# Reordering a fused attention and FP4 feed-forward kernel, with two small tiles moved to PSUM

### Which function is being tuned?

```python
# x: (32, 256, 128); 64 heads of 64; FFN 352; blocks of 16
def attn(x):
    q = relu(heads(x @ Wq)) * SCALE; k = relu(heads(x @ Wk)); v = heads(x @ Wv)
    kv = einsum('bsid,bsjd->bsdj', k, v)
    out = einsum('bsid,bsdj->bsij', q, kv)
    norm = einsum('bsid,bsd->bsi', q, k.sum(axis=2))
    return (out / (norm[..., None] + EPS)).reshape(b, s, h * h) @ Wo + bo
def ffn(x):      # both operands of each linear are FP4-quantised in blocks of 16
    h = silu(fp4_linear(x, w_gate)) * fp4_linear(x, w_up)
    return fp4_linear(h, w_down)
x = layernorm(x + attn(x))
x = layernorm(x + ffn(x))
```

### What was edited?

It moves the first residual (r1) and the block maxima of x (the second half of xsc) from SBUF into the last 128 columns and eight more columns of the PSUM bank TB0. The transpose of the next tile's x, with its two copies, goes from between v and k to behind gate. On TensorE the transposes of h go behind the last k, and down behind the first part of q; the transpose of xq goes ahead of out group 1. On GpSimd the copy of q (`q_stay`) is one instruction instead of four, the bias add goes ahead of `x_back`, and `rstd_2` behind the second low part of o. The load of x_res is issued first in its turn.

```diff
@@ -55,7 +55,7 @@
 SB = 4
 NK = S // SB
 OR = 2
-STAYS = 4
+STAYS = 1
 EB = 4
 NE = HALF // EB
 NR = 4
@@ -155,7 +155,7 @@
         both = sb("both", [P, P])
         warm = sb("warm", [P, 1])
         consts = sb("consts", [P, 7])
-        r1, x1, xm, xq = (sb(v, [T, DIM]) for v in ("r1", "x1", "xm", "xq"))
+        x1, xm, xq = (sb(v, [T, DIM]) for v in ("x1", "xm", "xq"))
         xqT = sb("xqT", [P, T])
         xsc = sb("xsc", [T, 2, DIM // BLK])
         sig, h = (sb(v, [T, FFN]) for v in ("sig", "h"))
@@ -173,6 +173,8 @@
         DN = TB1[:, 3 * T:3 * T + DIM]
         H = TB1[:, 0:FFN]
         Y = TB0[:, 0:DIM]
+        XMAX = TB0[:, FFN:FFN + DIM // BLK]
+        R1 = TB0[:, 3 * T:3 * T + DIM]
 
         def slot_cols(u):
             k = 2 * SLOT[u]
@@ -293,6 +295,10 @@
                              qnat[e * 2:e * 2 + 64, l, par].rearrange("p k e s -> p k (e s)")).then_inc(s_qbd, 16)
 
             def iteration(t):
+                if t.mid:
+                    if t.back:
+                        sp.wait_ge(s_r1, t.b + 1)
+                    sp.dma_start(x_res[:, :], x_t[bass.ts(t.m, T), :]).then_inc(s_xres, 16)
                 if t.attend:
                     sp.wait_ge(s_qlo, (t.n * NC))
                     q_move(1, 0)
@@ -308,20 +314,16 @@
                     sp.wait_ge(s_read["v"], chunks)
                     move(v4[t.par], vsw, s_vswap, vm[0], 0)
                 if t.mid:
-                    if t.back:
-                        sp.wait_ge(s_r1, t.b + 1)
-                    sp.dma_start(x_res[:, :], x_t[bass.ts(t.m, T), :]).then_inc(s_xres, 16)
-                if t.mid:
                     move(o4[t.par], osw, s_oswap, om[1], 1)
                 if t.front:
                     move(v4[t.par], vsw, s_vswap, vm[1], 1)
                 if t.mid:
                     move(o4[t.par], osw, s_oswap, om[2], 2)
+                if t.front:
+                    move(v4[t.par], vsw, s_vswap, vm[2], 2)
                 if t.live(-2):
                     sp.wait_ge(s_xps, t.n + 2)
                     sp.dma_start(x_in[:, :], x_t[bass.ts(t.n + 2, T), :]).then_inc(s_x, 16)
-                if t.front:
-                    move(v4[t.par], vsw, s_vswap, vm[2], 2)
                 if t.end:
                     sp.wait_ge(s_yo, t.e + 1)
                     sp.dma_start(out_t[bass.ts(t.e, T), :], y_out[:, :]).then_inc(s_store, 16)
@@ -398,6 +400,8 @@
                     return
                 if i == 0:
                     pe.wait_ge(s_oswap, (t.m + 1) * 48)
+                    if t.more:
+                        pe.wait_ge(s_xlo, t.n + 2)
                     if t.back:
                         pe.wait_ge(s_gs, t.b + 1)
                     elif t.front:
@@ -416,9 +420,9 @@
                     return
                 pe.wait_ge(s_x, (t.n + 2) * 16)
                 if t.back:
-                    pe.wait_ge(s_r1, t.b + 1)
-                elif t.attend:
-                    pe.wait_ge(s_ks, t.n)
+                    pe.wait_ge(s_gs, t.b + 1)
+                else:
+                    pe.wait_ge(s_ks, t.n + 1)
                 nc.tensor.transpose(TB0[:, 0:T], x_in[:, :], ident[:, :]).then_inc(s_xps, 1)
 
             def h_transpose(t):
@@ -439,10 +443,8 @@
             def k_sum(t):
                 if t.front:
                     pe.wait_ge(s_tree, (t.n + 1) * 3)
-                    if t.more:
-                        pe.wait_ge(s_xlo, t.n + 2)
-                    elif t.back:
-                        pe.wait_ge(s_r1, t.b + 1)
+                    if t.back:
+                        pe.wait_ge(s_xsc, t.b + 1)
                     nc.tensor.matmul(TB0[:, 0:T], both[:, :], k_acc[:, 0:T], start=True, stop=True).then_inc(s_ksps, 1)
 
             def xq_transpose(t):
@@ -468,23 +470,23 @@
                     pe.wait_ge(s_ffnw, 1)
                 project(t, "v", 2)
                 project(t, "v", 3)
-                x_transpose(t)
                 project(t, "k", 0)
                 project(t, "k", 1)
-                h_transpose(t)
                 project(t, "k", 2)
                 project(t, "k", 3)
                 if t.is_(1):
                     transpose_down_weights()
-                down(t)
+                h_transpose(t)
                 out_group(t, 0)
                 project(t, "q", 0)
+                down(t)
                 k_sum(t)
+                xq_transpose(t)
                 out_group(t, 1)
-                xq_transpose(t)
                 gate_up(t)
                 project(t, "q", 1)
                 out_group(t, 2)
+                x_transpose(t)
                 out_group(t, 3)
                 project(t, "q", 2)
                 out_group(t, 4)
@@ -658,29 +660,29 @@
                 if t.is_(0):
                     weight_hi("q")
                 v_hi(t, 3)
-                x_hi(t)
                 k_first(t)
                 if t.is_(0):
                     weight_o_hi()
                 q_stay(t, 1, 0)
+                q_stay(t, 0, 0)
                 hq_copy(t)
-                q_stay(t, 0, 0)
                 norm_o(t, 0)
                 x1_keep(t)
                 k_sums(t)
                 if t.is_(1):
                     down_weights()
+                xq_copy(t)
                 o_hi(t, 0)
                 norm_o(t, 1)
-                xq_copy(t)
                 q_hi(t, 0)
                 sigmoid(t)
                 o_hi(t, 1)
                 norm_o(t, 2)
+                x_hi(t)
                 norm_o(t, 3)
-                y(t)
                 q_hi(t, 1)
                 o_hi(t, 2)
+                y(t)
                 o_hi(t, 3)
                 norm_o(t, 4)
                 norm_o(t, 5)
@@ -846,12 +848,12 @@
                 if t.back:
                     dve.wait_ge(s_xb, t.b + 1)
                     dve.wait_ge(s_y, t.b + 1)
-                    nc.vector.tensor_tensor(r1[:, :], Y, x_res[:, :], ALU.add).then_inc(s_r1, 1)
+                    nc.vector.tensor_tensor(R1, Y, x_res[:, :], ALU.add).then_inc(s_r1, 1)
 
             def stats_1(t):
                 if t.back:
                     dve.wait_ge(s_r1, t.b + 1)
-                    nc.vector.bn_stats(st1[:, :], r1[:, :]).then_inc(s_st1, 1)
+                    nc.vector.bn_stats(st1[:, :], R1).then_inc(s_st1, 1)
 
             def before_mean_1(t):
                 if t.back:
@@ -864,20 +866,20 @@
             def x_one(t):
                 if t.back:
                     dve.wait_ge(s_rs1, t.b + 1)
-                    nc.vector.scalar_tensor_tensor(out=x1[:, :], in0=r1[:, :], scalar=mv1[:, 0:1],
+                    nc.vector.scalar_tensor_tensor(out=x1[:, :], in0=R1, scalar=mv1[:, 0:1],
                                                    in1=rs1[:, 0:1].to_broadcast([T, DIM]), op0=ALU.subtract,
                                                    op1=ALU.mult).then_inc(s_x1, 1)
 
             def x_max(t):
                 if t.back:
                     dve.wait_ge(s_x1, t.b + 1)
-                    nc.vector.tensor_reduce(xsc[:, 1, :], blocks(x1[:, :]), AX.X, ALU.max,
+                    nc.vector.tensor_reduce(XMAX, blocks(x1[:, :]), AX.X, ALU.max,
                                             apply_absolute_value=True).then_inc(s_xmax, 1)
 
             def x_scale(t):
                 if t.back:
                     dve.wait_ge(s_xmax, t.b + 1)
-                    nc.vector.tensor_scalar(xsc[:, 0, :], xsc[:, 1, :], 1.0 / 6.0, 1e-12, ALU.mult,
+                    nc.vector.tensor_scalar(xsc[:, 0, :], XMAX, 1.0 / 6.0, 1e-12, ALU.mult,
                                             ALU.max).then_inc(s_xsc, 1)
 
             def x_recip(t):
@@ -995,7 +997,6 @@
                 x_scale(t)
                 k_add(t, 2)
                 x_recip(t)
-                x_lo(t)
                 x_norm(t)
                 k_add(t, 3)
                 x_top(t)
@@ -1021,6 +1022,7 @@
                 recip(t, 2, 1)
                 scale_o(t, 2)
                 h_scale(t)
+                x_lo(t)
                 recip(t, 3, 1)
                 scale_o(t, 3)
                 h_recip(t)
@@ -1154,12 +1156,12 @@
                 rstd_1(t)
                 h_back(t)
                 q_stay(t)
+                x_bias(t)
                 x_back(t)
                 o_lo(t, 0)
                 q_lo(t, 0)
+                o_lo(t, 1)
                 rstd_2(t)
-                x_bias(t)
-                o_lo(t, 1)
                 q_lo(t, 1)
                 o_lo(t, 2)
                 o_lo(t, 3)
```

### What does the profiler show before the change?

The page is one execution under the profiler, slowest core; times in us unless marked ns, Lnnn a source line. Parts: engine busy times, 40 slices in busy tenths (PEclk is TensorE's granted clock), DMA queues, the critical chain, the costliest instruction groups (busy, mean ns, idle before and its releaser), DMA issues.

```text
span 2256.5 us, 89008 instructions
## 1 busy us (share of the span) xinstructions
PE 2053.0 (91%) x37963; PEld 1958.4 (87%) x37963; DVE 1809.7 (80%) x3487; ACT 1601.0 (71%) x3210; POOL 1727.8 (77%) x2384
## 2 busy tenths in 40 slices
PE   4899999999999999999999999999999999999985
PEld 3798998998898898998898898898898899899874
DVE  6778878878878878888887887887887887887874
ACT  4677777777777777777777777777777777777762
POOL 4587787787787787787788778778778778778772
PEclk9899999999999999999999999999999999999986
DMA  6466666666666766756756766766766766666661
GB/s 195 100 137 145 142 134 138 149 128 138 149 131 135 151 132 135 157 126 136 154 129 133 154 132 131 155 133 130 151 135 130 149 138 131 146 142 130 141 130 34
DMA packets 523218, 308.34 MB, mean 137 GB/s; under 512 B 275590, under 2 KB 497734, under 8 KB 522310
## 3 DMA queue, kind: packets, MB, share of 16 engines
q1 hardware_dynamic: 522822, 302.65, 62.4%
HBM read 17.38 MB, written 4.19 MB: 10 GB/s over the span
## 4 chain that ended last, share of the span: by engine, by line
PE 39%; DVE 31%; POOL 15%; ACT 7%; issue 5%; DMA 2%; SPq 0%; DVEq 0%; POOLq 0%; ACTq 0%
PE ps L409 15%; DVE k_acc L775 9%; PE ps L362 8%; PE ps L364 8%; PE ps L363 8%; POOL q_nat L1082 7%; DVE v_st L793 5%; POOL o_st L1092 4%; DVE q L810 3%; ACT q_nat L609 3%; DVE k_acc L786 3%; ACT v_st L541 3%; DVE x L867 2%; DVE o L828 2%; POOL small L1100 2%
## 5 line engine op out<-in xcount | busy, mean ns | idle before, releaser
L1092 POOL TENSOR_TENSOR o_st<-o,o_st 128x256 bf16<-128x256 f32 x1024 | 663.2, 680 | 100.4 <-ACT o_st L651 100.4
L1082 POOL TENSOR_TENSOR q_nat<-q,q_nat 128x512 bf16<-128x512 f32 x512 | 589.4, 1174 | 32.1 <-ACT q_nat L609 31.1
L828 DVE TENSOR_TENSOR o<-ps,rec 128x512 f32<-128x512 f32 x512 | 354.2, 692 | 263.9 <-POOL o_st L1092 257.2
L362 PE MATMUL ps<-v_st,q_bd 128*128 128x66 bf16 x4096 | 457.0, 199 | 67.7 <-DVE o L828 62.0
L362 PEld LDWEIGHTS ps<-v_st,q_bd 128*128 128x128 bf16 x4096 | 420.1, 114 | 86.9 <-DVE o L828 69.4
L363 PE MATMUL ps<-v_st,q_bd 128*128 128x66 bf16 x4096 | 454.7, 198 | 0.0
L364 PE MATMUL ps<-v_st,q_bd 128*128 128x66 bf16 x4096 | 453.3, 197 | 0.0
L651 ACT CAST o_st<-o 128x256 bf16<-128x256 f32 x1024 | 357.6, 402 | 117.8 <-DVE o L828 112.7
L363 PEld LDWEIGHTS ps<-v_st,q_bd 128*128 128x128 bf16 x4096 | 417.6, 116 | 0.4 <-issue 0.4
L364 PEld LDWEIGHTS ps<-v_st,q_bd 128*128 128x128 bf16 x4096 | 417.0, 115 | 0.0
L409 PE MATMUL ps<-w_o,o_st 128*128 128x128 bf16 x6144 | 377.5, 220 | 5.2 <-DMA o_st<-swap 5.2
(11 more groups left out here) (130 smaller groups left out, 5413.6 us busy)
## 6 DMA issues: line engine op xcount, KB each, us to landing
q_bd<-q_nat SPq DMA_DIRECT2D x256, 256.0 KB, 3.9
swap<-v_st SPq DMA_DIRECT2D x64, 576.0 KB, 5.2
v_st<-v_st SPq DMA_DIRECT2D x64, 576.0 KB, 6.1
v_st<-swap SPq DMA_DIRECT2D x64, 576.0 KB, 6.6
swap<-o_st SPq DMA_DIRECT2D x64, 512.0 KB, 4.9
o_st<-o_st SPq DMA_DIRECT2D x64, 512.0 KB, 7.4
o_st<-swap SPq DMA_DIRECT2D x64, 512.0 KB, 6.0
x_in<-in_L_attn_x SPq DMA_DIRECT2D x64, 64.0 KB, 5.9
```

Of the source, the lines that this page charges most:

```text
L362: nc.tensor.matmul(dst, lhs(0), rhs(0), start=True, stop=False)
L828: nc.vector.tensor_tensor(o32[:, g % OR, :].rearrange("p (s b e) -> p s b e", b=2, e=HALF), slot_cols(("out", g))[:, :, 0:PW].rearrange("p ...
L1082: last = nc.gpsimd.tensor_tensor(qnat[:, 1, a, :, e, :], src[:, a], qnat[:, 0, a, :, e, :], ALU.subtract)
L1092: last = nc.gpsimd.tensor_tensor(lo[:, :, a], src[:, a], hi[:, :, a], ALU.subtract)
```

### How fast was the old version?

| | before |
|---|---|
| median of three runs | 2255.24 us (2254.98 to 2257.67) |
| profiled execution | 2258.28 us, span 2256.5 us |
| TensorE matmul busy | 2053.0 us (91%) |
| VectorE busy | 1809.7 us (80%) |
| ScalarE busy | 1601.0 us (71%) |
| GpSimd busy | 1727.8 us (77%) |
| mean granted TensorE clock | 0.983 |

### Faster or slower?

Change in run time: -2.9%.

The changed kernel takes 2189.43 us (2188.07 to 2189.8) against 2255.11 us: a ratio of 0.9705, interval 0.9689 to 0.9722, or 65.7 us less. The forecast was 2178 us.

The account below looks back on a forecast made before the run. TensorE, busy 91% of the span, sets the pace; 124 us of its waits less 30 us of new and remaining waits and 17 us for collisions gives 77 us gained: 2178 us, 8 in 10 between 2150 and 2222.

Parts of the forecast that it names:

- The out group's wait would vanish: TensorE's wait for VectorE's division, 64.6 us, should vanish as GpSimd's low part of o comes about 1.7 us earlier.
- The waits of gate and the k sum would vanish: TensorE's waits of gate for xqT (39.3 us) and of the k sum for the folds (20.3 us) should go.
- The new waits: 30 us of new and remaining waits, including xq's transpose behind the second residual, 0.2 to 0.3 us a tile.
- GpSimd's chain as the next limit: GpSimd's chain gains only some 1.2 us a tile before it becomes the next limit.
- PSUM frees the residual's scaling: VectorE's LayerNorm scaling, 0.94 us against about 0.3 by size, loses its hold by GpSimd's copy with input in PSUM.
- The rival to the prediction, 2345 us: PSUM doesn't free VectorE's scaling; held 2.9 us later, to the undivided copy's end: about 2345 us; slower given 0.09.
- One part or four: GpSimd's 4.09 us copy of q in one part does no harm, given the scaling's input in PSUM.

### Why was the prediction nearly right in the sum, and where its steps failed?

**The main cause.** The kernel became 65.7 us faster chiefly because GpSimd's second low part of o no longer stands behind 1.7 us of small LayerNorm work and the bias add, while ScalarE's write of y_out moved out of the way with it. VectorE's division overwrites a buffer that this low part reads, so it had to wait for it, and TensorE waited 0.96 us a tile for the division. With these moves undone on GpSimd alone the changed kernel took 2239.2 us, 49.8 us of the gain lost. With them, y_out and the earlier load of x_res included, as the only change to the kernel before, it took 2201.3 us against 2256.1 us, 54.9 us of gain.

**The out group's wait would vanish: right.** It stood for 64.6 us and 5.0 us are left. But the reasoning named GpSimd's order alone, and that alone, put into the kernel before, made it 48.5 us slower (2305.3 us). ScalarE's y_out needs the last of the small operations and stood ahead of the second high part of q; ScalarE waited 1.58 us for it and GpSimd then 1.70 us for ScalarE. The step was right only by a line of the diff that the prediction did not mention.

**The waits of gate and the k sum would vanish: right, and worth less than their totals.** Of 39.3 and 20.3 us, 0.9 and 1.7 us are left in TensorE's list. The kernel that has only GpSimd's and y_out's moves (2201.3 us) still had 39.5 and 12.5 us of them. The whole change is 11 to 12 us faster than that kernel: 49 us less of these waits, the new waits that came with them, and the tiles in PSUM netted that much together.

**The new waits: mis-sized.** The forecast gave the transpose of xq 0.2 to 0.3 us a tile behind the second residual; it is 0.65 us, 41.2 us in all. VectorE gets to that residual late: it runs three sums of k, three folds and the quantisation of x between 1113.69 and 1119.77 almost without idle time, then the division, and starts the residual at 1120.53. Two more waits hold 0.34 us (for ScalarE's copies of q, 22.5 us in all) and about 0.26 us a tile. The latter shows as only 0.09 us between TensorE's matmuls; it is a wait of its weight load for the low part of v, 27.4 us in all against 7.6 us before:

```profile
1109.46 0.10 PEld L364 LDWEIGHTS ps<-xT,w_v 128*128 128x128 bf16 x1 [0.26 <-DVE v_st L795]
```

Together that is 1.25 us a tile, 80 us in all, where the prediction allowed 47 us. The sum came out near because it had left out something else: in the trace a matmul starts about 0.17 us before the end given for the one ahead of it (1109.15, where that one is given until 1109.32), and at a wait that overlap is lost too. There were five breaks in a tile (0.31, 0.62, 0.96 and two of 0.04 to 0.05 us) and there are two now (the one at v apart): three fewer, 0.51 us a tile, an estimate from those rows. Gaps of 1.98 us fell to 0.99 us; with 0.51 us of overlap and less 0.26 us at v that makes 1.24 us, where the first-to-last distance shows 1.13 us. So 33 us too little for the new waits and about 33 us left out for the overlap cancelled each other; that the sum came within 11 us was in part luck.

**GpSimd's chain as the next limit: not shown.** The tile became 1.13 us shorter where the prediction gave that chain 1.2 us, but no run tests the chain, and GpSimd still idles 3.74 and 1.99 us in the tile. Moving the second residual ahead of the division took the wait at xq from 0.65 to 0.25 us and still did not make the kernel faster (2195.7 us, 6.3 us more), as the first scaling of q then came later behind ks. This fits a pace set by a ring of engines that wait for one another, in which the length of one wait does not say what its removal brings; which link of it has slack is not settled by these runs.

**PSUM frees the residual's scaling: true of the hold, but not what freed it here.** In the kernel before, that operation took 0.94 us and ended with the first quarter of GpSimd's copy. After the change it starts before the copy from the third tile on and takes 0.36 us even from SBUF. With only GpSimd's and y_out's moves made, the tile in SBUF and the copy in four parts, it took 0.36 us at the median, and the scaling of the block maxima 0.16 instead of 0.55 us: the new order alone had undone both holds. What PSUM saves beside the undivided copy is the scaling of the block maxima, 0.15 instead of 0.76 us. The rival to the prediction, 2345 us, took the residual's scaling to be held to the end of the undivided copy; with both tiles in SBUF the kernel took 2224.1 us, since the scaling met that hold in two early tiles only (2.67 and 3.60 us, against 0.34 us in the same tiles with its input in PSUM).

The Trainium skill, "SBUF — State Buffer", section "Who interferes with whom", has it that a VectorE instruction with two SBUF inputs contends with a GpSimd instruction that reads SBUF, that tensor_scalar can contend too where its operands allow a 2-port mode, and that the one issued first has the shared ports for its whole length while the other fully blocks. The traces agree in both forms: in the kernel before, the residual's scaling ended at 1111.23 behind a part that ended at about 1111.1; with the tiles in SBUF beside the undivided copy, that of the maxima ended at 1133.34 with the copy at 1133.31; the residual's scaling was not held where it started ahead of the copy, and with one operand in PSUM neither was.

**One part or four: right.** With four parts the changed kernel took 2188.8 us, the same. The half microsecond falls into 3.7 us in which GpSimd waits anyway.

**What stays open.** How the last 11 to 12 us divide between TensorE's order, with the places of x's transpose and copies, and the two tiles was not tried, nor the whole change with the tiles in SBUF and the copy in four parts. Nor is it shown why GpSimd's moves alone cost 48.5 us instead of merely bringing nothing. The tiles in PSUM are worth 35 us beside the undivided copy, but leaving the copy undivided was worth nothing by itself.

### What carries over to other kernels?

Before you move an operation later on one engine, look up everything that waits for its result on the other engines, and what stands behind those waits: here one unmoved line of ScalarE turned 55 us of gain into 49 us of loss. Count what a new order makes wait as carefully as what it frees, and read new waits from the in-order engine that has to release them: the residual came late because of what VectorE does ahead of it. The two VectorE operations seen here, started from SBUF inside a long GpSimd one, cost what was left of the long one; one operand in PSUM, or a start ahead of it, avoided that.

### What did the runs show of the hardware that was not expected?

An operation of eight columns on VectorE (0.15 us) was held to the end of GpSimd's undivided copy while its input lay in SBUF: 0.77 us at the median, started 2.9 us into the copy, and 3.29 us where it started 0.3 us into it. With its input in PSUM it was never above 0.17 us. With the tiles back in SBUF (min/median/max in ns):

```profile
L882 DVE TENSOR_SCALAR xsc<-xsc x64: 153/765/3294, 143.1 to 2198.8; 128x8 f32<-128x8 f32 x64
```

GpSimd's copy of 64x2048 bf16 takes 3.60 us in one part and 4.04 us in four, so 0.15 us for each further instruction.
